# Issuing every second load of the first middle pieces from POOL instead of SP, in a five-way multi-hot embedding kernel

**Trace summary.** One profiled execution on the slowest core, in us unless ns is written; L12 is line 12 of the kernel. 1 busy time (PEld: TensorE's weight loads), 2 busy tenths in 40 slices (PEclk: granted clock), 3 DMA queues, 4 the chain that ended last, 5 costly groups with the idle time before them and its releaser, 6 DMA issues.

```text
span 133.0 us, 2798 instructions
## 1 busy us (share of the span) xinstructions
PE 111.5 (84%) x1210; PEld 60.9 (46%) x1210; DVE 89.4 (67%) x71; ACT 89.0 (67%) x97; POOL 4.6 (3%) x18
## 2 busy tenths in 40 slices
PE   0089999999987796976968869999999799699990
PEld 0054645666644343443444435554545446355660
DVE  0117191999959457494584845849988999998662
ACT  3185191957759567595685946859568598797660
POOL 7600000000000000000000000000000000000000
PEclk9999856999999999999999999999999999999997
DMA  3999999999999999999999999999999999999912
GB/s 116 414 443 416 421 437 438 438 427 416 410 432 443 438 426 410 427 421 437 427 432 427 421 418 438 418 421 432 421 432 432 413 432 412 414 406 399 350 51 79
DMA packets 5371, 52.83 MB, mean 397 GB/s; under 512 B 608, under 2 KB 1248, under 8 KB 2544
## 3 DMA queue, kind: packets, MB, share of 16 engines
q1 hardware_dynamic: 5216, 52.53, 94.1%
q10 hardware_dynamic: 144, 0.13, 0.3%
HBM read 52.01 MB, written 0.66 MB: 396 GB/s over the span
## 4 chain that ended last, share of the span: by engine, by line
DMA 51%; PE 42%; ACT 3%; DVE 1%; issue 0%; ACTq 0%
DMA ring<-x_piece 47%; PE emb_ps_person L337 18%; PE emb_ps_movie L337 12%; DMA head<-x_piece 4%; PE emb_ps_company L337 4%; ACT floats L272 3%; PE narrow_ps_person L357 3%; PE narrow_ps_movie L357 3%; PE decade_ps L349 1%; PE decade_ps L365 1%; PE category_ps L337 1%; PE narrow_ps_company L357 1%; DVE result_decade L328 0%; PE decade_ps L438 0%; DVE inverse L292 0%
## 5 line engine op out<-in xcount | busy, mean ns | idle before, releaser
L272 ACT CAST floats<-ring 128x1024 f32<-128x1024 int32 (+1 forms) x86 | 81.6, 1013 | 32.9 <-DMA ring<-x_piece 27.7
L315 DVE TENSOR_TENSOR running_person<-running_person,ring 128x1536 f32<-128x1536 f32 x23 | 40.4, 1758 | 22.1 <-DMA ring<-x_piece 20.8
L337 PE MATMUL emb_ps_person<-floats,ring 128*64 128x256 f32 x368 | 44.2, 389 | 8.3 <-ACT floats L272 8.3
L337 PEld LDWEIGHTS emb_ps_person<-floats,ring 128*64 128x64 f32 x368 | 23.2, 136 | 26.9 <-ACT floats L272 18.4
L337 PE MATMUL emb_ps_movie<-floats,ring 128*64 128x256 f32 x232 | 28.8, 389 | 2.5 <-ACT floats L272 2.5
L315 DVE TENSOR_TENSOR running_movie<-running_movie,ring 128x1536 f32<-128x1536 f32 (+2 forms) x15 | 23.7, 1581 | 2.3 <-DMA ring<-x_piece 0.6
L337 PEld LDWEIGHTS emb_ps_movie<-floats,ring 128*64 128x64 f32 x232 | 14.5, 136 | 13.8 <-ACT floats L272 7.7
L337 PE MATMUL emb_ps_person<-floats,head 128*64 128x256 f32 x20 | 4.8, 643 | 7.2 <-ACT floats L272 7.2
L315 DVE TENSOR_TENSOR running_company<-running_company,ring 128x1536 f32<-128x1536 f32 x4 | 7.0, 1759 | 3.8 <-DMA ring<-x_piece 3.6
L357 PE MATMUL narrow_ps_person<-floats,ones 128*32 128x128 f32 (+1 forms) x200 | 8.6, 285 | 0.0
L337 PE MATMUL emb_ps_company<-floats,ring 128*64 128x256 f32 x64 | 8.0, 390 | 0.4 <-ACT floats L272 0.3
(11 more groups left out here) (69 smaller groups left out, 42.0 us busy)
## 6 DMA issues: line engine op xcount, KB each, us to landing
ring<-x_piece SPq DMA_DIRECT2D x17, 2304.0 KB, 21.8
ring<-x_piece SPq DMA_DIRECT2D x2, 1728.0 KB, 19.6
head<-x_piece SPq DMA_DIRECT2D x2, 1152.0 KB, 6.9
ring<-x_piece SPq DMA_DIRECT2D x3, 576.0 KB, 15.4
ring<-x_piece SPq DMA_DIRECT2D x5, 288.0 KB, 14.9
ring<-x_piece SPq DMA_DIRECT2D x1, 1152.0 KB, 16.2
ring<-x_piece SPq DMA_DIRECT2D x1, 864.0 KB, 17.9
mixed<-x_mixed SPq DMA_DIRECT2D x1, 640.0 KB, 6.6
```

The costliest lines, as they stand in the source:

```text
L272: nc.scalar.copy(unit_floats(u)[:, 0:n * BATCH], indices(i, c, n)).then_inc(converted, 1)
L315: nc.vector.tensor_tensor(total, total, indices(i, c, n), ALU.add).then_inc(summed, 1)
L337: last = nc.tensor.matmul(ps[h * FACTORS:(h + 1) * FACTORS, :], w, idx[:, h * HALF:(h + 1) * HALF], start=start, stop=stop)
```

**Timings so far.**

- median of 3 runs: 134.84 us (134.78 to 135.16)
- profiled execution, its own time: 134.83 us
- its span in the profile: 133.0 us
- PE / VectorE / ScalarE / POOL busy: 111.5 / 89.4 / 89.0 / 4.6 us
- SP's queue (q1), share of 16 DMA engines: 94.1%
- HBM read / written: 52.01 / 0.66 MB
- chain that ended last: DMA 51%, PE 42%, ScalarE 3%

**Computes.**

```python
decades = d @ W_dec
decades = _norm_rows(decades, jnp.sum(d, axis=1))
movies = m @ W_mov
decades = _norm_rows(decades, jnp.sum(m, axis=1))
categories = _norm_rows(c @ W_cat, jnp.sum(c, axis=1))
persons = _norm_rows(p @ W_per, jnp.sum(p, axis=1))
companies = _norm_rows(q @ W_com, jnp.sum(q, axis=1))
# d (512, 12), m (512, 7500), c (512, 32), p (512, 12500), q (512, 2500); all int32
# _norm_rows(emb, s) = emb / s where s != 0, else emb
```

**Patch.** The pieces 3, 5, 7, 9, 11, 13 and 15 are issued by POOL, after the memsets it does at the start; the others stay with SP, in their order. The waits ahead of each load are the same as before, now on the engine that issues it.

```diff
+BY_POOL = range(len(HEAD) + 1, len(HEAD) + 15, 2)
...
+        def last_in_slot(slot):
+            return max(k for k, p in enumerate(PIECES) if p.home == "ring" and p.slot == slot)
...
             for i in range(N_PIECES):
-                before = BEFORE_SLOT.get(i, -1)
-                if before >= 0:
-                    emptied = max(k for k, p in enumerate(PIECES) if p.home == "ring" and p.slot == before)
-                    sp.wait_ge(products, UNITS_TO[emptied])
-                    sp.wait_ge(summed, ADDS_TO[emptied])
+                if i in BY_POOL:
+                    continue
+                if i in BEFORE_SLOT and BEFORE_SLOT[i] >= 0:
+                    sp.wait_ge(products, UNITS_TO[last_in_slot(BEFORE_SLOT[i])])
+                    sp.wait_ge(summed, ADDS_TO[last_in_slot(BEFORE_SLOT[i])])
                 load(i)
...
             for name in ("company", "movie", "late"):
                 nc.gpsimd.memset(running[name][:], 0.0).then_inc(cleared, 1)
+            for i in BY_POOL:
+                if BEFORE_SLOT[i] >= 0:
+                    pool.wait_ge(products, UNITS_TO[last_in_slot(BEFORE_SLOT[i])])
+                    pool.wait_ge(summed, ADDS_TO[last_in_slot(BEFORE_SLOT[i])])
+                pool.dma_start(tile_of(i), x_pieces[i]).then_inc(loaded[i], 16)
```

**Effect.** The edit cost 0.91% of the run time.

| | before | after |
|---|---|---|
| time, median | 134.92 us (134.78 to 135.16, 4 runs) | 136.33 us (135.89 to 136.43, 4 runs) |
| ratio, 95% interval | | 1.0091 (1.007 to 1.0112) |
| span in the profile | 133.0 us | 134.1 us |

The changed kernel is slower, by about 1.4 us. The profiled execution of it was the fastest of the four (135.89 us), so the trace shows 1.1 us of the difference. The ratio is the recorded estimate; the quotient of the two medians, 1.0105, lies inside its interval.

The account below looks back on a forecast made before the run. The prediction took the stream of loads, with DMA engines busy at 428 GB/s, to set the time where the change acts. It subtracted 0.5 us for a better rate: 134.84 - 0.5 = 134.3 us, range 132.5 to 136.4.

Parts of the forecast that it names:

- the loads come in pairs every 11 us and the average stays: Middle stretches: two open queues share the engines, each load of a pair takes about 11 us, average stays 5.5 us.
- the delay of the first ring piece: PE's first ring piece may come 1 to 2 us later, taken back by the idle 4 us of every 22.
- the rate term: Middle loads: two queues hide each other's gaps, 14 pieces run at about 431 instead of 428 GB/s, giving 0.5 us back.
- the tail should look the same: End of the kernel: pieces from number 16 on go in order through SP again, so no change there.
- the way to a slower time: POOL's queue or alternation costs rate or leaves a slot waiting; at 416 GB/s 2.2 us more, 137.0 us; slower 0.31.

**Why the prediction was wrong.**

The prediction was 134.3 us, a gain of 0.5 us; the measured time was 136.33 us, a loss of 1.4 us, ratio 1.0091 (1.007 to 1.0112). It lay within the stated range of 132.5 to 136.4 us, but on the other side of no change, and the only ways to a slower time that the prediction gave, a lost load rate and a slot left waiting, did not occur: that the range held was luck.

**The main cause.** With seven loads moved to POOL's queue the loads land in pairs. The last of the pairs, pieces 14 and 15, lands at 88.1 us, so VectorE begins the sums of piece 14 at 88.11 us instead of 83.56 us. From that point to the end of its sums for the movie table VectorE had waited only 1.85 and 0.60 us; it uses this up and still ends these sums 2.36 us later (125.25 us instead of 122.89 us). PE, which adds these sums up over the partitions, came to them 1.48 us after their end before; now it is ready at the same time, 124.42 us, but waits 0.87 us for them, and the end moves by about 1 us. The chain that ended last went through VectorE for 35% of the span after the change, for 1% before. Two runs show the cause. With the last pair alone put back to SP, and six loads still on POOL, the kernel took 134.75 us, ratio 0.9995 (0.9986 to 1.0004). With some 5 us of VectorE's work behind the pair left out (the divisions of persons and companies) and all seven loads on POOL, it took 134.82 us; the kernel before took 134.78 us with the same work left out. A third run shows that it takes no second queue: with every load on SP, but load 15 issued ahead of 14, the kernel took 137.92 us. There PE was late as well, since it stood idle for 5.71 us.

**Right: the loads come in pairs every 11 us and the average stays.** ScalarE's casts began at 66.16, 77.16 and 88.17 us, on two pieces each time, and the load rate in the middle was 428 and 427 GB/s. The Trainium skill, in "DMA: Bandwidth & Descriptors", section "Queues, rings and completion order", says that each DMA engine goes round between the queues that have work, a packet at a time. The trace agrees that the queues share the engines, as two loads land together every 11 us where one landed every 5.5 us; that the turn changes by packets no run here shows.

**Too small: the delay of the first ring piece.** The prediction had PE's first ring piece come 1 to 2 us later, taken back in PE's idle time. ScalarE's cast of it began 8.02 us later (24.20 us instead of 16.18 us) and PE's products 2.92 us later (25.65 us instead of 22.73 us). It was taken back, as the run with six loads on POOL shows.

**Wrong: the rate term.** The prediction gave two queues 3 GB/s more, worth 0.5 us, from the best slices of the profile. There was none: 428 GB/s before, 428 and 427 after, with the engines busy throughout in both. The good slices were the upper part of a spread that both kernels show (up to 443 GB/s in each), not a rate that a second queue sets free. The Trainium skill says in "DMA: Bandwidth & Descriptors", section "Issuing engines are not separate DMA queues", that starting transfers on several engines "will only save the time on the sequencer it takes to initiate the DMA". The trace agrees as far as the rate goes: 428 GB/s before, 428 and 427 after.

**Wrong: "the tail should look the same", because loads from 16 on go through SP in order.** This was the step that failed. The loads did look the same again (ScalarE's wait at 113.86 us beside 113.88 us), but the work on them didn't. The prediction checked the slack of PE alone, in the stretches up to 90 us, where PE was busy for 82 to 86% of the time, and left out VectorE. Between 90 and 114 us both were tight before the change: VectorE was busy for 22.32 of 24.00 us, PE for 22.24. PE caught up: back to back, its groups of 32 matmul records took 3.63 to 3.67 us, where they had taken 3.92 to 4.08 us, and it was ready for the movie sums at 124.42 us, before at 124.44 us. VectorE did not: it has 3.65 us of sums for most pieces, one every 5.5 us, and two divisions of about 3 us to fit in as well, and its work took 34.85 us from piece 14 to the end of the movie sums where it had taken 34.87 us. Of the 4.55 us that piece 14 came late it took back 2.19 us.

**Wrong: the way to a slower time.** The prediction saw it in a lost rate or a slot left waiting (137.0 us). Neither shows between 40 and 114 us, where the DMA engines were busy throughout; the loss came with the rate unchanged.

The earlier pairs cost nothing, as the run with six loads on POOL shows (134.75 us). In the kernel before, VectorE waited 1.7 to 2.2 us for each piece between 43 and 84 us; in the changed kernel it waited about 3.6 us for each pair from 55 to 88 us, so it had caught up each time.

What stays open: the profiled execution of the changed kernel was the fastest of its four, and its trace accounts for 1.1 of the 1.4 us. In the profiled executions of two other kernels with this alternation the loads of a pair landed 4.4 us apart instead of together. That alone gained VectorE nothing in the one without the divisions, where the company sums ended at 93.68 us, in the changed kernel at 93.65 us; what makes the other 0.3 us was not measured.

**What to carry to other kernels.**

Here, with the DMA engines busy throughout, a second issuing queue gave no bandwidth (428 GB/s before, 428 and 427 after); it changed when data landed, and the piece needed next came later for the sake of one needed afterwards. Check the slack of every engine that consumes the data, in the stretch behind the place where the order changes and up to the end. The busy share over the whole span misled here: VectorE's was 67%, PE's 84%, and VectorE was the one that couldn't catch up. If two queues are wanted, let the alternation end while the consumers still have idle time: one pair fewer made it free here.

**What the runs showed that wasn't expected.**

With loads from POOL and SP mixed the rate was that of SP alone (428 and 427 GB/s beside 428); six loads from POOL left the time unchanged (ratio 0.9995). One load from POOL out of turn cost more than seven in alternation: 137.19 us beside 136.33 us. In its trace piece 14 came at 88.96 us, in that of the seven at 88.11 us, and piece 13 at 83.46 us, in the kernel before at 78.18 us.

PE ran slower after a pause. With loads 14 and 15 exchanged on SP, PE was idle for 5.71 us and then took 6.30 us for a group of 32 matmul records that took 4.08 us before. With load 15 alone on POOL, it was idle for 5.79 us and then took 3.50 us for 16 records that took 2.03 us before. These are the stretch from 88 us of the run with the exchanged loads, three microseconds of that group, and the slow group of the run with load 15 alone on POOL; the columns are busy us (instructions) of PE, PEld, VectorE, ScalarE, POOL, then the granted clock of PE, DMA share, GB/s:

```profile
88.00:114.00 26.00, 23.31 (x252) 14.50 (x254) 22.01 (x18) 20.53 (x24) 0.00 (x0) 0.87 1.00 423
91.00:94.00 3.00, 3.00 (x16) 1.62 (x14) 2.73 (x3) 3.00 (x5) 0.00 (x0) 0.50 1.05 449
84.61:88.11 3.50, 3.50 (x20) 1.78 (x24) 2.37 (x2) 2.79 (x3) 0.00 (x0) 0.54 0.99 421
```

Between 91 and 94 us the granted clock was 0.50, the lower of its two levels (1.2 GHz); from 97 us on it was 1.00 (2.4 GHz), as in the kernel before between 90 and 114 us. In the changed kernel the clock was 0.92 and 0.94 on average in the middle stretches, where PE waits for a pair of loads. That cost nothing: it was back at 1.00 from 90 us on, and PE was ready for the movie sums at 124.42 us, before at 124.44 us.
